# First 15 tiles of a GNN edge loop gathered raw from x and normalised per edge

### What does this kernel compute?

```python
x1 = layernorm(x)                                      # 1250 x 512
msg = relu(x1[src] + edge_attr @ W_e + b_e)            # 21250 x 512
aggr = segment_sum(msg, dst, num_segments=1250)
h = (1 + eps) * x1 + aggr
h = silu(bn(h @ W1 + b1)); x = x + silu(bn(h @ W2 + b2))
x = x + ffn(layernorm(x))                              # 16 experts, top 156 tokens each
```

### What was edited?

The first three steps (15 tiles) gather f32 rows of `x` itself, for which GpSimd needs the indices and the number of passes, but not the table; it waits for the table before step 3. These 15 tiles are normalised where they land, ahead of step 0, by new functions: VectorE takes statistics and low halves and normalises tiles 1 and 3 of each step, ScalarE normalises the others and converts all to the high half. The index and pass computations of the setup move ahead of the statistics of x; the conversions of `W_e` and `b_e` move behind the table. The edge halves are made two steps ahead instead of one, at tile 3 of a step; their transposes are copied at tile 1.

```diff
@@ -47,6 +47,7 @@
...
+    EARLY = 3
...
@@ -86,12 +87,9 @@
 
         def edges_landed(w, g, b, place):
 
-            if place == 2:
-                to = 1 - b
-                return to, w * (32 * 9) + ((32 * 9) if b == 0 else (32 * 10))
-            to = (place * 2 + b + 1) % RING
+            to = b if place == 2 else (place * 2 + b + 2) % RING
             uses = SB // RING + (to < SB % RING)
-            return to, w * (32 * uses) + (g * 16 + (32 - 16 * place + 32 * (to == 0)))
+            return to, w * (32 * uses) + (32 * uses + 32 if place == 2 else g * 16 + (32 + 16 * place))
...
@@ -216,6 +219,22 @@
 
             return rows[:, r * J + j, :, :] if r < 2 else late_rows[r - 2][:, j, :, :]
 
+        def raw_row(q):
+
+            return row(q // J, q % J)[0:P].rearrange("p w h -> p (w h)").bitcast(F32)
+
+        def early32(q):
+
+            return raw[q // 8][0:P].rearrange("p a w -> p (a w)")[:, q % 8 * H:(q % 8 + 1) * H]
+
+        by_dve = (1, 3)
+
+        def norm_count(w, i, k):
+
+            return (w * EARLY + i) * (1 + len(by_dve)) + (NT // XG + 1 + k)
+
+        assert EARLY * J <= 16 and EARLY < RING
+
         msg = big[0:P, half:2 * half].bitcast(F16).rearrange("p (s w h) -> p s w h", w=2, h=H)
         tabs = msg
...
@@ -332,12 +351,7 @@
                                  ).then_inc(edge_in[i % RING], 16)
 
             load_edges(0)
-
-            sp.wait_ge(be_lo, 1)
-            for to in (rows, late_rows[0][:, 0:J], late_rows[1][:, 0:J]):
-                to = to[P:P + 1].rearrange("p s w h -> p s (w h)")
-                sp.dma_start(to, be16[:].rearrange("p w h -> p (w h)").unsqueeze(1)
-                             .to_broadcast([1, to.shape[1], 2 * H])).then_inc(be_rows, 16)
+            load_edges(1)
 
             for g in range(NT // XG):
                 sp.wait_ge(tab_lo, (g + 1) * XG)
@@ -346,30 +360,31 @@
                                  tabs[r0:r1, g * XG:(g + 1) * XG, :, :].rearrange("p t w h -> p t (w h)")
                                  ).then_inc(tab_out, 16)
 
+            sp.wait_ge(param_lo, 1)
+            for to in (rows, late_rows[0][:, 0:J], late_rows[1][:, 0:J]):
+                to = to[P:P + 1].rearrange("p s w h -> p s (w h)")
+                sp.dma_start(to, be16[:].rearrange("p w h -> p (w h)").unsqueeze(1)
+                             .to_broadcast([1, to.shape[1], 2 * H])).then_inc(be_rows, 16)
+
             sp.wait_ge(pass_ready, 1)
             n_pass = sp.value_load(n_pass_i[0:1, 0:1], min_val=1, max_val=1 + NWIN)
 
             assert SB // 4 == F1
             with sp.Fori(0, n_pass) as w:
-                sp.wait_ge(edge_lo, w * SB + 1)
-                load_edges(1)
+                sp.wait_ge(edge_lo, w * SB + 2)
                 load_edges(2)
-                for i in range(SB - 2):
-                    if i % 4 == 0:
+                for i in range(SB - 1):
+                    sp.wait_ge(edge_lo, w * SB + (i + 2 if i < SB - 3 else i + 3))
+                    load_edges((i + 3) % SB)
+                    if i % 4 == 2:
                         h = i // 4
                         k, c = h // 2, slice(h % 2 * H, (h % 2 + 1) * H)
                         sp.dma_start(W1_32[:, k, c], W1_t[:, k, c]).then_inc(w1_in, 16)
                         sp.dma_start(W2_raw[:, h * H:(h + 1) * H], W2_t[:, h, :]).then_inc(w2_in, 16)
-                    if i < SB - 3:
-                        sp.wait_ge(edge_lo, w * SB + (i + 1))
-                        load_edges(i + 3)
-                    else:
-                        sp.wait_ge(edge_lo, w * SB + (i + 3))
-                        load_edges(0)
-                    if i % 4 == 3:
-                        sp.wait_ge(w1_in, w * (16 * F1) + (h * 16 + 16))
-                        sp.wait_ge(w2_in, w * (16 * F1) + (h * 16 + 16))
-                        sp.sem_inc(weights_turn, 1)
+                    if i % 4 == 0 and i > 0:
+                        sp.wait_ge(w1_in, w * (16 * F1) + i // 4 * 16)
+                        sp.wait_ge(w2_in, w * (16 * F1) + i // 4 * 16)
+                        sp.sem_inc(turn, 1)
 
             def load_expert(e, m):
...
@@ -437,7 +452,6 @@
                       allow_small_or_imprecise_dtypes=True).then_inc(iotas, 1)
             pool.iota(lane_bits[:], [[0, 1]], base=0, channel_multiplier=1).then_inc(iotas, 1)
             pool.wait_ge(src_i_ready, 1)
-            pool.wait_ge(tab_out, 16 * NT)
             pool.wait_ge(pass_ready, 1)
             n_pass = pool.value_load(n_pass_i[0:1, 0:1], min_val=1, max_val=1 + NWIN)
 
@@ -445,17 +459,20 @@
                 for i in range(SB):
                     ago = RING if i >= SB % RING else SB % RING
                     pool.wait_ge(msg_ps, w * (SB * J) + (CREDIT + (i - ago + 1) * J))
-                    pool.sem_inc(pool_turn, 1)
+                    if i == EARLY:
+                        pool.wait_ge(tab_out, 16 * NT)
+                    pool.sem_inc(turn, 1)
                     for j in range(J):
-                        pool.indirect_dma_start(row(i % RING, j)[0:P].rearrange("p w h -> p (w h)"), None, node_rows,
-                                                bass.IndirectOffsetOnAxis(src_i[:, i, j:j + 1], 0)
+                        to, table = (raw_row(i * J + j), x) if i < EARLY else (
+                            row(i % RING, j)[0:P].rearrange("p w h -> p (w h)"), node_rows)
+                        pool.indirect_dma_start(to, None, table, bass.IndirectOffsetOnAxis(src_i[:, i, j:j + 1], 0)
                                                 ).then_inc(row_in[i % RING][part(j)], 16)
 
             def gather(e):
                 pool.wait_ge(idx_ready, e + 1)
                 if e >= XR:
                     pool.wait_ge(xT_ps, (e - XR) * 2 + 2)
-                pool.sem_inc(pool_turn, 1)
+                pool.sem_inc(turn, 1)
                 for a in range(2):
                     pool.indirect_dma_start(xg[e % XR][:, a, :], None, token_rows,
                                             bass.IndirectOffsetOnAxis(idx[:, e, a:a + 1], 0)
...
@@ -523,10 +540,6 @@
             load_table(ACT.Sqrt)
 
 
-            act.wait_ge(params_in, 64)
-            act.activation(We_hi[:], We32[:], ACT.Copy, scale=E_SCALE).then_inc(We_hi_ready, 1)
-            act.activation(be16[:, 0, :], be[:], ACT.Copy).then_inc(be_hi, 1)
-
             def deviations(g):
                 act.wait_ge(mv_ready, g + 1)
                 act.activation(std[:, g * XG:(g + 1) * XG], mean_var[:, g * XG:(g + 1) * XG, 1], ACT.Sqrt,
@@ -546,17 +559,25 @@
                 if g + 1 < NT // XG:
                     deviations(g + 1)
                 normalise(g)
+            act.wait_ge(params_in, 64)
+            act.activation(be16[:, 0, :], be[:], ACT.Copy).then_inc(param_hi, 1)
+            act.activation(We_hi[:], We32[:], ACT.Copy, scale=E_SCALE).then_inc(param_hi, 1)
             act.wait_ge(eps_ready, 1)
-            for t in range(NT):
...
                 act.activation(aggT[:, :, t * P:(t + 1) * P],
                                bank[t % 2][:, 0:HK * P].rearrange("p (k n) -> p k n", k=HK),
                                ACT.Copy, scale=eps1[:, 0:1]).then_inc(xt_sb, 1)
+
+            for t in range(NT):
+                node_columns(t)
             act.wait_ge(gate_in, 16)
             act.activation(gate16[:, :, 0, :], gate_s[:], ACT.Copy, scale=W_SCALE).then_inc(gate_hi, 1)
 
-            act.wait_ge(edge_in[0], 32)
-            act.activation(edge_hl[0][:, :, 0, :], edge[0], ACT.Copy).then_inc(edge_hi, 1)
+            for i in range(2):
+                act.wait_ge(edge_in[i], 32)
+                act.activation(edge_hl[i][:, :, 0, :], edge[i], ACT.Copy).then_inc(edge_hi, 1)
             act.wait_ge(edge_tr, 2)
             act.activation(edge_T[0][:, :, 0:P], bank[5][:].bitcast(F16)[:, 0:J * 128]
...
@@ -564,14 +585,14 @@
             n_pass = act.value_load(n_pass_i[0:1, 0:1], min_val=1, max_val=1 + NWIN)
 
             def step(w, g, b, place):
-                i = w * (SB // 2) + g
-                n = i * 2 + b
+                n = w * SB + (g * 2 + b)
                 to, landed = edges_landed(w, g, b, place)
-                act.wait_ge(edge_in[to], landed)
-                act.wait_ge(edge_tr, n + 1)
-                act.activation(edge_hl[1 - b][:, :, 0, :], edge[to], ACT.Copy).then_inc(edge_hi, 1)
                 for j in range(J):
                     if j == 3:
+                        act.wait_ge(edge_in[to], landed)
+                        act.wait_ge(edge_tr, n + 2)
+                        act.activation(edge_hl[b][:, :, 0, :], edge[to], ACT.Copy).then_inc(edge_hi, 1)
+                    if j == 1:
                         act.wait_ge(edge_tr, n + 3)
                         act.activation(edge_T[1 - b][:, :, 0:P], bank[5][:].bitcast(F16)[:, 0:J * 128]
                                        .rearrange("p (j c) -> p j c", j=J)[:, :, 0:P],
@@ -581,8 +602,32 @@
```

(193 more changed lines are left out.)

### What does the profiler show before the change?

The page is one execution under the profiler, slowest core; times in us unless marked ns, Lnnn a source line. Parts: engine busy times, 40 slices in busy tenths (PEclk is TensorE's granted clock), DMA queues, the critical chain, the costliest instruction groups (busy, mean ns, idle before and its releaser), DMA issues.

```text
span 710.6 us, 14596 instructions
## 1 busy us (share of the span) xinstructions
PE 522.3 (74%) x5341; PEld 381.3 (54%) x5341; DVE 459.8 (65%) x1105; ACT 364.7 (51%) x624; POOL 359.1 (51%) x257
## 2 busy tenths in 40 slices
PE   1249879788797879879979994810499997978830
PEld 1225546455454556545534553610499987978830
DVE  5636667566565657676348657778679995968610
ACT  1935545455454546574346406640069885858720
POOL 1047878878778787700000000230337886968742
PEclk9969999999999999999998997755579998989975
DMA  8368898978879796626300033632168998833332
GB/s 187 116 170 200 200 212 200 220 203 204 207 198 219 199 210 178 177 55 226 119 0 1 1 118 116 206 107 99 33 190 258 277 270 239 233 73 67 64 38 35
DMA packets 75136, 108.73 MB, mean 153 GB/s; under 512 B 32110, under 2 KB 36649, under 8 KB 75092
## 3 DMA queue, kind: packets, MB, share of 16 engines
q0 software_dynamic: 43712, 53.95, 32.3%
q1 hardware_dynamic: 30210, 53.64, 25.7%
q10 hardware_dynamic: 1170, 0.55, 0.4%
HBM read 95.09 MB, written 12.79 MB: 152 GB/s over the span
## 4 chain that ended last, share of the span: by engine, by line
PE 29%; DMA 23%; POOL 17%; issue 12%; DVE 10%; ACT 5%; ACTq 1%; POOLq 0%; DVEq 0%; SPq 0%
PE bank L1258 14%; DMA out<-rows_z,idx 9%; DMA pair<-node_rows,edge_home 7%; POOL big L450 7%; POOL pair L450 5%; DMA big<-node_rows,edge_home 4%; PE bank L1239 4%; POOL out L469 4%; PE bank L1274 3%; POOL big L460 2%; PE bank L1224 2%; PE bank L1226 1%; PE bank L1217 1%; DMA big<-token_rows,idx 1%; DMA pair<-in_L_gnn_b_e 1%
## 5 line engine op out<-in xcount | busy, mean ns | idle before, releaser
L1258 PE MATMUL bank<-big,pair 128*128 128x156 f16 (+2 forms) x1824 | 172.7, 255 | 10.0 <-DVE big L966 5.3
L902 DVE SCALAR_TENSOR_TENSOR big<-bank,big 125x512 f16<-125x512 f32 x170 | 116.2, 689 | 90.9 <-ACT big L581 89.4
L581 ACT ACTIVATE big<-bank 125x512 f16<-125x512 f32 x170 | 101.5, 597 | 133.6 <-PE bank L1239 133.3
L1258 PEld LDWEIGHTS bank<-big,pair 128*128 128x128 f16 x1824 | 141.1, 101 | 37.3 <-issue 7.1
L450 POOL DMA_INDIRECT big<-node_rows,edge_home x90 | 110.9, 1232 | 66.6 <-issue 64.2
L450 POOL DMA_INDIRECT pair<-node_rows,edge_home x80 | 97.7, 1221 | 24.4 <-issue 22.5
L469 POOL DMA_INDIRECT out<-rows_z,idx x32 | 79.9, 2496 | 37.6 <-issue 15.6
L480 POOL TENSOR_TENSOR big<-aggT,big 125x512 f16<-125x512 f32 x10 | 11.3, 1159 | 160.6 <-ACT big L643 160.6
L1217 PEld LDWEIGHTS bank<-edge_home,big 125*128 125x128 f16 x1400 | 64.8, 98 | 36.5 <-issue 3.3
L460 POOL DMA_INDIRECT big<-token_rows,idx x32 | 56.2, 1757 | 52.1 <-DVE idx L1111 43.9
L1239 PE MATMUL bank<-pair,ident_scaled 126*125 126x512 f16 x160 | 49.9, 394 | 29.5 <-DMA pair<-node_rows,edge_home 29.4
(11 more groups left out here) (207 smaller groups left out, 876.9 us busy)
## 6 DMA issues: line engine op xcount, KB each, us to landing
raw<-in_L_ffn_w SPq DMA_DIRECT2D x14, 1024.0 KB, 7.1
edge_home<-in_L_ffn_w SPq DMA_DIRECT2D x6, 1024.0 KB, 6.9
xs_home<-in_L_ffn_w SPq DMA_DIRECT2D x6, 1024.0 KB, 7.7
aggT<-in_L_ffn_w SPq DMA_DIRECT2D x6, 1024.0 KB, 7.5
pair<-in_edge_attr SPq DMA_DIRECT2D x35, 140.0 KB
raw<-in_L_gnn_W SPq DMA_DIRECT2D x16, 256.0 KB, 7.7
xs_home<-in_x SPq DMA_DIRECT2D x5, 448.0 KB
node_rows<-big SPq DMA_DIRECT2D x5, 448.0 KB
```

Of the source, the lines that this page charges most:

```text
L581: act.activation(msg[:, b * J + j, 0, :], bank[j][0:P, :], ACT.Relu).then_inc(msg_hi, 1)
L902: dve.scalar_tensor_tensor(out=msg[:, b * J + j, 1, :], in0=bank[j][0:P, :], scalar=0.0, in1=msg[:, b * J + j, 0, :], op0=ALU.max, op1=ALU ...
L1258: last = pe.matmul(bk, weights(i, k), values(j, k), start=(begin and p == k == 0), stop=(end and p == 2 and k == n - 1), skip_group_check= ...
```

### What were the times without the change?

| what | value |
|---|---|
| time, median of 3 runs | 715.82 us (710.69 to 717.74) |
| the profiled execution | 712.81 us, span 710.6 us |
| busy: TensorE, VectorE, ScalarE, GpSimd | 522.3, 459.8, 364.7, 359.1 us |
| chain that ended last | PE 29%, DMA 23%, POOL 17%, issue 12%, DVE 10%, ACT 5% |
| gathers of the edge loop (L450) | 90 + 80 of 1232 and 1221 ns |
| VectorE's low half of a message (L902) | 170 of 689 ns |
| ScalarE's relu (L581) | 170 of 597 ns |

### What did the forecast say?

The prediction took GpSimd, which issues the gathers, to bound the edge loop. A chain of 33 us ahead of step 0 would move step 5 and everything after it by +3.5 us, giving 719 us, within 711 to 727.

### What happened to the run time?

The kernel now needs 0.91% more time.

The change makes the kernel about 0.9% slower: 726.46 us against 715.99 us before (medians of 26 runs each); the ratio is 1.0091, 95% interval 1.0059 to 1.0124, which is 6.5 us. (The ratio leaves disturbed runs out, the medians keep them, so that these differ by more.) The profiled execution took 726.63 us with a span of 724.7 us.

A forecast was written before the change was run, and what follows sets the result against it.

The forecast's parts named there:

- a move of under 1%: Whole kernel's time: a change within 1% either way, chance 0.60; over 1% faster had 0.15, over 1% slower 0.25.
- GpSimd's gathers bound the loop: Edge loop: GpSimd issues the gathers at 1.53 us each, 7.66 us a step, while TensorE waits for rows.
- Early gathers do not pay, since step 5 needs the slot of step 1, and step 1 waits for the normalisation of all 15 tiles: Loop start: up to 23 us saved taken alone, but the slot chain makes everything from step 5 on 3.5 us later.
- The first 15 gathers can start when the source indices are there, near 15 us: GpSimd ahead of the loop: first gather near 15 us instead of 43, taken alone saving up to 23 us.
- the forecast's 85: GpSimd's start of step 5: at 85 us instead of 81.6, once TensorE has ended step 1 near 85.
- Length of the chain: VectorE and ScalarE alternating before step 0: statistics 11, terms 4, rows with last low 18, 33 us in all.
- From the chain's end to step 5: VectorE begins step 0 near 76, first message split at 77, TensorE's five tiles 7.9 us, step 1 ends near 85.
- The edge halves two steps ahead do not show: Edge halves in the loop: taking them earlier relieves TensorE, which has slack; no size was given.
- The way to a clear loss: Early normalisation chain: longer handoffs start step 5 near 91 us and give 726 us; slower by over 1% had chance 0.25.

### Why the prediction gave the right direction and too small a loss

The forecast was 719 us, within 711 to 727, with a move of under 1% as the likeliest case: 715.8 us plus 3.5. The measured median is 726.5, half a microsecond inside the end of the range; by the ratio, 1.0091, the loss is 6.5 us.

**The main cause.** The kernel is slower because 33.7 us of statistics and normalisation for 15 tiles (46.22 to 79.89 us) stand ahead of the edge loop's step 0 on VectorE. TensorE then finishes step 1 at 90.69, and GpSimd, whose gathers bound the loop, waits 20.0 us for ring slots. It had started 10.1 us earlier, so step 5 starts 10.0 us later (91.59 against 81.61), and the last gather 9.4 us later. With the raw gathers left out, and the rest of the change kept, step 5 started at 73.64 and the kernel took 0.9859 of the time before. With only 5 raw tiles the wait was 1.7 us and the ratio 0.9927. So the loss is a net: at step 5 the reordered setup gains 8.0 us, and the raw gathers with their normalisation lose 18.0. Of these 18.0, 6.1 fell away when GpSimd's credits (the counts of free slots) were granted earlier, and 8.2 when ScalarE's order was altered so that the two engines overlap (1.0 of it as the chain began sooner); each alone brought the kernel level with the one before (1.0017 and 1.0031), and the two together were not run.

**GpSimd's gathers bound the loop: held.** 1.53 us an issue, and behind step 5's first gather no wait over 0.4 us, in the change as before. In every kernel that was run, the shift of step 5 came back at the last gather within 1.5 us. That the time moves by as much held only roughly: 9.4 us at the last gather are 6.5 us in the ratio (interval 4.2 to 8.9), and in the other four kernels the two differ by up to 4 us either way.

**Early gathers do not pay, since step 5 needs the slot of step 1, and step 1 waits for the normalisation of all 15 tiles: held, and it was the point that mattered.** Fifteen gathers ahead looked like 23 us. When the credits were granted early, the first gather started at 14.30 us, 29 us before that of the kernel before, and step 5 was 3.9 us later all the same.

**"The first 15 gathers can start when the source indices are there, near 15 us": failed.** They started at 33.14. The indices were there by 9.9 and the number of passes at 12.2, but GpSimd also waits for the ring's initial credits, and VectorE gives these with a bare semaphore increment behind the whole table (its L887, at 31.80, is the last instruction ahead of it). The profile's row of that gather does not show it: its wait of 29.34 us is put down to "issue" and names no engine. It had to be read from the code. Step 5 came 6.6 us later than the forecast's 85, and 3.2 of these are this step's: the chain on VectorE began at 46.22, when step 0's rows had landed, and not near 43. (The others are 0.7 us in the chain's length and 2.7 behind its end, below.) With that one line moved, the early part began at 41.83 and step 5 started at 85.50. That this is so near the forecast is partly luck: a begin 1.2 us too early and a chain 0.6 us shorter (32.4) offset most of what the forecast left out behind the chain.

**Length of the chain: held, with misses that cancel.** Forecast 33 us, measured 33.7: the statistics took 11.0 (11), the terms 4.9 (4), the rows with their low halves 16.8 (18), and 1.1 was a wait for the second step's rows that the sum did not have. That VectorE and ScalarE alternate was read from the order of their programs. With ScalarE's deviations put behind its rows, so that its rows ran beside VectorE's statistics, step 0 began 6.8 us earlier on VectorE and step 5 8.2 us earlier.

**From the chain's end to step 5: too short.** Forecast 1 us to the first message and 7.9 us for TensorE's five tiles, 9 in all; measured 79.89 to 91.59, 11.7. TensorE took up again after 1.7 us, not 1. The five tiles themselves took 8.2 us between their row matmuls (82.53 to 90.69), at a mean granted clock of 0.67; the stretch of the kernel before that the forecast took for them, 51 to 59 us, had 0.67 too, so that this term was sized rightly. (1.0 is the level of 2.4 GHz, 0.5 that of 1.2; TensorE had idled 10.34 us ahead of them.) Left out were the edge product of the first tile (0.9 us) and the time from TensorE's last matmul to GpSimd's first gather (0.9 us).

**The edge halves two steps ahead do not show: consistent.** In the kernel without raw gathers, which keeps them, GpSimd waited for a slot 0.3 us at most. No run took them out alone, so that TensorE's slack is the reason is not shown.

**The way to a clear loss came out in its numbers, and by luck.** The forecast named longer handoffs in the chain, with step 5 near 91 and a time of 726 us. Step 5 came at 91.59 and the median was 726.46, but the chain was only 0.7 us longer than forecast; the late credits and the stretch behind the chain put step 5 there. And 715.8 us plus the 6.5 of the ratio would be 722.3.

A gather's line in the profile also needs care. The Trainium skill, in "Perfetto Trace Analysis", section "DMA Instruction — SWDGE (GPSIMD)", says that the profiled end of such an instruction is the end of descriptor generation and not of the data movement. The trace agrees as to the data: the fifth raw gather's line ends at 40.65 us (39.44 + 1.21), and VectorE's statistics wait for the step's rows until 46.22.

### What carries over to other kernels?

What an engine that bounds a loop through a ring gains by an early start is limited by its consumer: here a start 29 us earlier than before still left step 5 3.9 us later, as the ring of four steps was full. So ask what the consumer's step 1 waits for, and add that up along both engines' program orders before counting the producer's head start. Work moved ahead of the loop was cheap while it ended before the ring ran full (5 tiles, 10.3 us of work: 1.7 us of waiting), and most of it was paid beyond (15 tiles, 33.7 us: 20.0 us). Read from the code every semaphore that the early producer waits for, the initial credits too: here the trace put a wait of 29.34 us for them down to no engine.
